# Routing work and layer 1's normalisation moved from VectorE to GpSimd, with the layer border reordered

**Profile.** The page is one execution under the profiler, slowest core; times in us unless marked ns, Lnnn a source line. Parts: engine busy times, 40 slices in busy tenths (PEclk is TensorE's granted clock), DMA queues, the critical chain, the costliest instruction groups (busy, mean ns, idle before and its releaser), DMA issues.

```text
span 826.9 us, 9595 instructions
## 1 busy us (share of the span) xinstructions
PE 730.9 (88%) x3328; PEld 476.8 (58%) x3328; DVE 522.5 (63%) x826; ACT 382.2 (46%) x663; POOL 404.8 (49%) x340
## 2 busy tenths in 40 slices
PE   3998898879998867789999996559899999998997
PEld 1654454445554534478889864326777556655665
DVE  7468998999999999819834357877577010002342
ACT  1443544244543622368764417645545565544321
POOL 1025597657988889955542235232016443455000
PEclk9998999999999989999999955688799999999999
DMA  8000002002200100685470041000000000000011
GB/s 327 1 0 1 0 2 101 1 1 75 99 17 17 63 13 20 161 200 167 138 228 5 1 158 27 0 1 1 1 1 1 0 1 1 0 1 1 25 39 39
DMA packets 25679, 40.00 MB, mean 48 GB/s; under 512 B 10840, under 2 KB 18904, under 8 KB 25184
## 3 DMA queue, kind: packets, MB, share of 16 engines
q1 hardware_dynamic: 23136, 35.16, 13.6%
q0 software_dynamic: 2496, 4.24, 1.5%
HBM read 31.45 MB, written 11.91 MB: 52 GB/s over the span
## 4 chain that ended last, share of the span: by engine, by line
PE 52%; DVE 33%; issue 6%; DMA 3%; POOL 3%; ACT 1%; SPq 1%; DVEq 0%; POOLq 0%; ACTq 0%
DVE ps L547 6%; DVE tK L554 6%; DVE tK L540 5%; PE ps L1201 5%; PE ps L1399 4%; PE state L1270 4%; PE state L1606 3%; PE state L1599 3%; PE state L1593 3%; PE ps L1615 3%; PE state L1655 3%; PE ps L1646 2%; DVE pred L594 2%; PE state L1644 2%; PE state L1348 2%
## 5 line engine op out<-in xcount | busy, mean ns | idle before, releaser
L1740 POOL TENSOR_TENSOR tI<-tJ,tDE 128x512 f32<-128x512 f32 x128 | 161.2, 1293 | 66.8 <-ACT tJ L923 66.3
L1270 PE MATMUL state<-tK,fx 128*128 128x512 f32 x256 | 130.1, 632 | 38.8 <-DVE tK L554 38.3
L923 ACT ACTIVATE tJ<-state 128x1024 f32<-128x1024 f32 x64 | 65.4, 1023 | 120.9 <-DVE tK L540 117.8
L1270 PEld LDWEIGHTS state<-tK,fx 128*128 128x128 f32 x256 | 46.6, 195 | 103.0 <-DVE tK L554 63.2
L1201 PE MATMUL ps<-tC,wt 128*128 128x512 f32 x192 | 98.4, 634 | 1.2 <-ACT tC L893 0.8
L540 DVE TENSOR_TENSOR tK<-state,tFG 128x1024 f32<-128x1024 f32 x62 | 75.3, 1215 | 11.8 <-PE state L1270 11.4
L547 DVE TENSOR_REDUCE ps<-tK 128x128 f32<-128x1024 f32 x64 | 78.4, 1225 | 1.1
L554 DVE TENSOR_TENSOR tK<-tFG,ps 128x1024 f32<-128x1024 f32 x64 | 77.8, 1215 | 1.1
L1284 PEld LDWEIGHTS ps<-fx,tI 128*128 128x128 f32 x512 | 57.7, 141 | 18.9 <-issue 16.4
L1820 POOL TENSOR_TENSOR tK<-tJ 128x512 f32<-128x512 f32 x28 | 34.6, 1266 | 62.0 <-PE ps L1615 54.4
L1284 PE MATMUL ps<-fx,tI 128*128 128x128 f32 x512 | 61.2, 273 | 2.0 <-ACT tFG L928 2.0
(11 more groups left out here) (272 smaller groups left out, 1464.2 us busy)
## 6 DMA issues: line engine op xcount, KB each, us to landing
tBH<-experts SPq DMA_DIRECT2D x12, 514.5 KB, 4.3
tDE<-experts SPq DMA_DIRECT2D x11, 514.5 KB, 4.5
xs<-blank SPq DMA_DIRECT2D x1, 2990.0 KB, 16.0
tBH<-xs SPq DMA_DIRECT2D x1, 2080.0 KB, 9.5
tA<-x SPq DMA_DIRECT2D x4, 512.0 KB, 6.7
tA<-x SPq DMA_DIRECT2D x1, 2048.0 KB, 7.6
tJ<-maps SPq DMA_DIRECT2D x2, 1024.0 KB, 10.0
tBH<-y SPq DMA_DIRECT2D x1, 2048.0 KB, 8.7
```

The costliest lines, as they stand in the source:

```text
L923: a.activation(copies[t % 2][:, hf * HALF:(hf + 1) * HALF], state[:, hf * HALF:(hf + 1) * HALF], ACT.Copy).then_inc(s(f"state_copied{hf}"), 1)
L1270: last = t_.matmul(state[:, c:c + SC], lhsT=F["nident"], rhs=outer[:, c:c + SC], start=False, stop=True, skip_group_check=True)
L1740: last = g.tensor_tensor(out, half(copies[t % 2], hf)[:, :, n * HD:(n + 1) * HD, :], q.unsqueeze(2).broadcast_to([P, H // 2, HD, HD]), ALU ...
```

**Starting point.**

| what | value |
|---|---|
| median of three runs | 825.53 us (825.43 to 829.59) |
| profiled execution, its own time | 828.68 us |
| its span | 826.9 us |
| busy: PE, DVE, ACT, POOL | 730.9, 522.5, 382.2, 404.8 us |
| token loop, 60 to 350 us: busy DVE | 269.9 us of 290 |
| scatter stretch, 200 to 350 us: busy POOL | 134.1 us of 150 |
| layer border, 509 to 598 us: busy PE, DVE, POOL | 66.2, 62.6, 19.1 us of 89 |

**Reference program.**

```python
xn = _layernorm(x)
x = x + _L0_attn_ref(xn, ...) + _L0_ffn_ref(xn, ...)
xn = _layernorm(x)
x = x + _L1_attn_ref(xn, ...) + _L1_ffn_ref(xn, ...)

def _L0_ffn_ref(...):                 # the routing in the token loop
    router_probs = jax.nn.softmax(xt @ Wr + br, axis=-1)
    gates = jnp.max(router_probs, axis=-1, keepdims=True)
    idx = jnp.argmax(router_probs, axis=-1)
    ...

def _L1_attn_ref(u, ...):             # the start of layer 1
    z = rmsnorm(u, pre_norm_w) @ in_proj_w.T
    z_pre = short_conv(z, K=3) + short_b
    x2, x1, v = jnp.split(z_pre, 3, axis=1)
    xv = x1 * v
    ...
```

**Change tried.** The routing of layer 0 is split: VectorE keeps the maxima, the comparisons, the scans and the expert numbers; GpSimd does the other elementwise steps; the late router logits are computed in step 1 and not in step 0. The 1e-6 on the norms is added by ScalarE. At the border the residual tiles are taken in another order over eight PSUM banks; mean and deviation of four tiles are made ahead of the other four; GpSimd normalises layer 1's tiles and makes the eight masked copies that ScalarE made (`enter`); VectorE has only taps there. The gate logits come after the loop over tiles, and the turning of gated tiles starts one round later.

```diff
+X1_ORDER = [NS - 1, 0, 1, NS - 2] + list(range(2, NS - 2))
+FIRST = 3
+GATED_AT = 6
+LATE_LOGITS = {(1, 0): (EARLY_LOGITS, 22), (1, 1): (22, T)}
...
             def norm_scales(g):
                 dve.wait_ge(s("norms_ready"), g + 1)
-                link(v.tensor_scalar(norms[:], norms[:], 1e-6, None, ALU.add))
                 v.reciprocal(norms[:], norms[:]).then_inc(s("scales_ready"), 1)
...
             def norm_roots(g):
-                a.activation(norms[:], norms[:], ACT.Sqrt).then_inc(s("norms_ready"), 1)
+                link(a.activation(norms[:], norms[:], ACT.Sqrt))
+                a.activation(norms[:], norms[:], ACT.Identity, bias=eps6).then_inc(s("norms_ready"), 1)
...
VectorE, route(t):
-                    v.tensor_tensor(m3[1], lg, over_e(top), ALU.subtract).then_inc(s("shifted"), 1)
-                    link(v.tensor_tensor(m3[0], m3[0], desc, ALU.mult))
-                    link(v.tensor_reduce(top, m3[1], AX.X, ALU.add))
-                elif t == 7:
+                elif t == 8:
+                    dve.wait_ge(s("route_pool"), 2)
                     dve.wait_ge(s("rows_ready"), 1)
                     v.reciprocal(rows3[:, :, P + 1], top).then_inc(s("gate_set"), 1)
...
GpSimd:
+            def over_experts(out, x, work, op):
+                link(g.tensor_tensor(work[:, :, 0:4], x[:, :, 0:4], x[:, :, 4:8], op))
+                link(g.tensor_tensor(work[:, :, 0:2], work[:, :, 0:2], work[:, :, 2:4], op))
+                return g.tensor_tensor(out, work[:, :, 0], work[:, :, 1], op)
+
+            def route(t):
+                if t == 3:
+                    pool.wait_ge(s("route_dve"), 1)
+                    g.tensor_tensor(m3[1], router, over_e(top), ALU.subtract).then_inc(s("shifted"), 1)
+                    g.tensor_tensor(m3[0], m3[0], desc, ALU.mult).then_inc(s("route_pool"), 1)
+                elif t == 6:
+                    pool.wait_ge(s("exp_ready"), 1)
+                    pool.wait_ge(s("onehot_ready"), 1)
+                    over_experts(top, m3[1], m3[3], ALU.add).then_inc(s("route_pool"), 1)
+                elif t == 9:
...
+                elif t == 12:
...
+                    g.tensor_copy(slot[:], top).then_inc(s("slots_ready"), 1)
...
VectorE, the border:
-            for n, i in enumerate(TURN_ORDER):
-                normalise(i, tA, tG).then_inc(s("xn_ready"), 1)
...
-                if n >= 3:
-                    gate_taps(n - 3)
-            for m in range(NS - 3, NS + 1):
+            dve.wait_ge(s("std_ready"), 7)
+            second_std(middle_tiles)
+            for m in range(NS + 1):
                 gate_taps(m)
...
GpSimd, the border:
+            for n in range(CH):
+                last = g.tensor_tensor(enter[:].rearrange("p (g a t) -> p g a t", g=NH, a=CH)[:, :, n, :], f3,
+                                       M["mask8"][:, n:n + 1].unsqueeze(2).broadcast_to([P, NH, T]), ALU.mult)
+            last.then_inc(s("enter_ready"), 1)
...
             for n, i in enumerate(TURN_ORDER):
+                pool.wait_ge(s("var_ready"), 5 if n < FIRST else 7)
+                for t in range(i * ST, (i + 1) * ST):
+                    last = g.tensor_scalar(tG[:, t * P:(t + 1) * P], tA[:, t * P:(t + 1) * P], mean[:, t:t + 1],
+                                           rstd[:, t:t + 1], ALU.subtract, ALU.mult)
+                last.then_inc(s("xn_ready"), 1)
+                pool.wait_ge(s("rstd2_ready"), 2 if n < FIRST else 3)
                 pool.wait_ge(s("xn_ready"), NS + n + 1)
                 g.tensor_tensor(tK[:, i * SC:(i + 1) * SC]...
...
+                if n >= GATED_AT - 1:
+                    gate_xv(n - GATED_AT + 1)
...
TensorE, after the loop over tiles:
+            pe.wait_ge(s("xnT_ready"), NS + NS)
+            gate_logits(0, T // 2)
+            turn_gated(NS - 4)
+            gate_logits(T // 2, T).then_inc(s("gate1_done"), 1)
             for i in range(NS - 3, NS):
                 turn_gated(i)
```

More of the change, by code:

```diff
@@ L235, in down_bank, with over_e, by_expert @@
             return ps[4][:] if i < NS - 1 else ps[0]
+        bt = brt[:].rearrange("p (t n) -> p t n", t=T)
+        m3 = [gates[:, n * T * E0:(n + 1) * T * E0].rearrange("p (t e) -> p t e", e=E0) for n in range(4)]
+        desc = F["descend"].unsqueeze(1).broadcast_to([P, T, E0])
+        top = small[:, 5 * T:6 * T]
+        def over_e(col):
+            return col.unsqueeze(2).broadcast_to([P, col.shape[1], E0])
+        router = bt[:, :, H:H + E0]
+        onehot, place = gates[:, 2 * T * E0:3 * T * E0], gates[:, 3 * T * E0:4 * T * E0]
+        def by_expert(tile):
+            return tile.rearrange("p (e t) -> p e t", t=T)
+        upto = gates[:, 0:T * E0]
+        ranks_sb = experts[0][:, 0:2 * T * E0]
+        before_t, before_p = ranks_sb[:, 0:T * E0], ranks_sb[:, T * E0:2 * T * E0]
+        count, ends, base = (small[:, 6 * T + n * E0:6 * T + (n + 1) * E0] for n in range(3))
+        passed = gates[:, 0:NT * E0].rearrange("p (j e) -> p j e", e=E0)
+        number = small[:, 7 * T:7 * T + NT]
         @block.sync
@@ L364, in invert_std, with second_var, second_std @@
                 link(v.reciprocal(r, r))
-            def second_var():
-                link(v.tensor_tensor(tmp1, rstd, rstd, ALU.mult))
-                v.tensor_tensor(var, var, tmp1, ALU.mult).then_inc(s("var_ready"), 1)
+            def second_var(tiles=all_tiles):
+                r, va, a1 = (tiles(x)[:, :, :, 0] for x in (rstd, var, tmp1))
+                link(v.tensor_tensor(a1, r, r, ALU.mult))
+                v.tensor_tensor(va, va, a1, ALU.mult).then_inc(s("var_ready"), 1)
+            def second_std(tiles):
+                r = tiles(rstd2)[:, :, :, 0]
+                v.reciprocal(r, r).then_inc(s("rstd2_ready"), 1)
             def early_stats(n):
@@ L393, in _ @@
             link(v.tensor_tensor(biasq[:], biasq[:], W["bqkv"], ALU.mult))
-            v.tensor_tensor(biasq[:], biasq[:], W["bconv"], ALU.add).then_inc(s("biasq_ready"), 1)
+            v.tensor_tensor(biasq[:], biasq[:], W["bconv"], ALU.add).then_inc(s("early_made"), 1)
             dve.wait_ge(s("xnT_ready"), 1)
@@ L398, in _ @@
                 last = v.tensor_copy(halo[:, t, :, 1:C], src[:, t, :, 0:C - 1])
-            last.then_inc(s("halo_ready"), 1)
+            last.then_inc(s("early_made"), 1)
             early_stats(PART_ORDER[2])
@@ L424, in _ @@
             correct(2)
[L426 to L432, removed]
             def take_logits(n):
@@ L440, in take_logits @@
                                 ALU.add).then_inc(s("logits_in"), 1)
[L442 to L453, removed]
             def route(t):
-                if t == 1:
-                    take_logits(1)
-                elif t == 2:
+                if t == 3:
                     dve.wait_ge(s("logits_in"), 2)
-                    link(v.tensor_reduce(top, lg, AX.X, ALU.max))
-                    v.tensor_tensor(m3[1], lg, over_e(top), ALU.subtract).then_inc(s("shifted"), 1)
-                    link(v.tensor_tensor(m3[0], lg, over_e(top), ALU.is_equal))
-                elif t == 3:
-                    link(v.tensor_tensor(m3[0], m3[0], desc, ALU.mult))
+                    link(v.tensor_reduce(top, router, AX.X, ALU.max))
+                    v.tensor_tensor(m3[0], router, over_e(top), ALU.is_equal).then_inc(s("route_dve"), 1)
+                elif t == 5:
+                    dve.wait_ge(s("std_ready"), 3)
+                    v.reciprocal(rstd2, rstd2).then_inc(s("rstd2_ready"), 1)
+                    dve.wait_ge(s("route_pool"), 1)
                     link(v.tensor_reduce(top, m3[0], AX.X, ALU.max))
@@ L484, in route @@
                 elif t == 9:
[L485 to L493, removed]
-                elif t == 11:
[L495 to L502, removed]
+                    v.tensor_tensor_scan(upto, G["reset"], before_t, 0.0, ALU.mult, ALU.add).then_inc(s("route_dve"), 1)
+                elif t == 11:
+                    dve.wait_ge(s("route_pool"), 3)
+                    v.tensor_tensor_scan(ends, G["reset"][:, 1:1 + E0], count, 0.0, ALU.mult, ALU.add).then_inc(s("route_dve"), 1)
+                    dve.wait_ge(s("route_dve"), 3)
+                elif t == 14:
+                    dve.wait_ge(s("slots_ready"), 1)
                     link(v.tensor_tensor(passed, ends.unsqueeze(1).broadcast_to([P, NT, E0]),
                                          G["tiles"].unsqueeze(2).broadcast_to([P, NT, E0]), ALU.is_le))
-                elif t == 14:
                     link(v.tensor_reduce(number, passed, AX.X, ALU.add))
@@ L563, in _ @@
                     spread_miss(t - 1, HI)
+                if t == 2:
+                    take_logits(1)
                 predict(t, LO)
@@ L598, in _ @@
                 dve.wait_ge(s("chained"), c + 1)
+            v.tensor_scalar(F["woT"], F["woT"], F["norm_w"], None, ALU.mult)
             dve.wait_ge(states_in, 16)
@@ L660, in _ @@
                 scale_o(n)
-            for i in range(NS):
```

(167 more changed lines are left out.)

28 lines of the change are left out of this document (5 added, 23 removed).

**Estimate beforehand.** VectorE was taken to set the token loop's pace, with GpSimd becoming the limit there while rows are scattered. 825.5 less 18 us in the loop and 11 us at the layer border gave about 797 us, from 786 to 809.

**After the run.** Faster: a run takes 2.6% less time than it did.

The kernel after takes 805.42 us (median of four runs, 803.39 to 806.95) where the kernel before took 825.89 us on the same chip: a ratio of 0.9741, with a 95% interval of 0.9704 to 0.9778, or 20.5 us less. The profiled execution has a span of 805.1 us against 826.9.

The account below looks back on a forecast made before the run.

Parts of the forecast that it names:

- The loop, predicted 18 us: Token loop: less work and waiting on VectorE, 23 us, of which 18 us are kept because GpSimd becomes the limit.
- The add of 1e-6: Token loop: eight adds go from VectorE to ScalarE, median 1.07 us, up to 3.3, some 10 us in all.
- fourteen instructions that left: Token loop: fourteen small routing instructions go from VectorE to GpSimd, at about 0.75 us each 10 us.
- the wait for GpSimd's rows: Token loop: VectorE's wait of 2.90 us before the gate's reciprocal falls away, as it asks one token step later.
- the deduction for GpSimd: Token loop while rows are scattered: GpSimd needs 8.5 us a step, VectorE about 8.1, so 18 of 23 us count.
- The border, predicted 11 us: Layer border: 11 us saved, the 7 us wait of TensorE for GpSimd's first gate product and some of the later one.
- the price of GpSimd's normalisation: Layer border: estimated from 1.25 us for 512 columns as 0.35 us for 128, 2.5 us a tile with second scaling.
- stays under the taps: Layer border: GpSimd's 2.5 us a tile stays under VectorE's taps, which run alone at 3.5 us a tile.
- from about where they began before: Layer border: VectorE's taps start about where they did before, as four tiles' statistics go ahead while GpSimd normalises three.
- The rival: Layer border: GpSimd normalisations of 128 columns over 2 us each, eight tiles outlast taps by 40 us, near 835 us; slower 0.02.

**Why the prediction was right on the whole, and wrong on the border.**

**The main cause.** The kernel is 20.5 us faster because VectorE's small instructions left the token loop. With the loop's part of the change alone the kernel took 800.94 us (0.9623 of the kernel before on that chip); with the border's part alone it took 834.68 us where the kernel before took 831.4 (1.0034, interval 1.0007 to 1.0062, so a little slower). VectorE sets the pace of the loop, and in the traces its last product starts at 320.8 us and not at 345.5.

The forecast, 797 us, missed by 8 us and not by more because its two errors have opposite signs: the loop gave 4.5 us more than was counted, the border 11 us less. That they cancel in part is luck.

**The loop, predicted 18 us, measured 22.5.** The mechanism held, and its parts had the right sizes. The add of 1e-6 was put at some 10 us, most of it waiting for GpSimd: moved alone to ScalarE it brought the loop's end forward by 10.8 us and the kernel from 831.85 to 819.14 us. In the traces 7.9 us of that had come through at the border's begin; another 4 us lie in the border, whose code was the same and where the granted clock of TensorE was higher (0.84 of full speed and not 0.76). The add lasted 0.22 us beside an idle GpSimd and 3.33 us where GpSimd was at work, and it ended 0.08 us behind GpSimd's last product. The Trainium skill, page "SBUF — State Buffer", section "SBUF: two separate sides", says that a VectorE instruction in a two-port mode and a GpSimd instruction lock a port pair that they share: the one that starts first has it for its whole length, and the other blocks. The trace agrees in that the add blocked; that it ran in such a mode no trace shows. The other 13.9 us of VectorE's 24.7 are the routing and the later logits together; fourteen instructions that left lasted 10.6 us, of which an estimated 5 us were waiting for GpSimd as in the add, and the wait for GpSimd's rows was 2.90. No run takes the routing and the logits apart.

The step that was mis-sized is the deduction for GpSimd. It was argued that GpSimd, with 8.5 us a step while it scatters, would become the limit and take back 5 us. GpSimd did go without a gap, at 34.1 us for four steps (212.86 to 246.94 us) against VectorE's 32.6. But it only fell behind. VectorE waited 6.3 us for TensorE's state in the whole loop (11.4 before) and, behind the loop's first step, 0.3 us for GpSimd, and the lag was paid once, at the end: GpSimd ended 8.0 us behind VectorE and not 5.8. The price was 2.2 us.

**The border, predicted 11 us, measured none.** In the traces it took, from layer 0's first output projection to the first product of the long convolution, 88.6 us before and 89.2 us after, at granted clocks of 0.76 and 0.79; the old border at 0.79, in the run with the loop's part alone, took 85.7. The step that failed is the price of GpSimd's normalisation, "0.35 us for 128, 2.5 us a tile". It was scaled down from a product of two tensors with 512 columns; the operation with a mean and a factor for each partition had no row. A nearer row was in the trace of the kernel before, GpSimd's product of 128 x 128 at 0.45 us (the last three numbers: us in all, mean ns, idle before). Below it all 32 normalisations of the kernel after (durations in ns, shortest, median, longest):

```profile
L1790 POOL TENSOR_TENSOR tC<-tC 128x128 f32<-128x128 f32 x1 | 0.5, 450 | 0.1
```

```profile
L1851 POOL TENSOR_SCALAR tFG<-tA,small x32: 786/796/811, 499.3 to 539.0; 128x128 f32<-128x128 f32 x32
```

At the product's 0.45 us a tile would have taken 2.8 us and stayed under the taps; one normalisation took 0.80 us. A tile takes GpSimd 4.3 us with the second scaling, 5.5 with a gate product, and TensorE waited 17.9 us for its tiles (9.5 for VectorE's before). The taps alone need 3.5 us a tile, so "stays under the taps" was false. With only a quarter of these instructions left in, the border fell from 89.2 to 78.9 us, at the same clock, and the kernel took 792.58 us (0.9524 of the kernel before on that chip). So three quarters of GpSimd's normalising are worth 10.3 us of the border. Even so the forecast gain did not show in full: 78.9 us are 6.8 us under the old border at the same clock, with 0.8 us of normalising a tile where the forecast had 1.4. This operation measured 0.80 us on GpSimd against 0.28 on VectorE (four in 1.11 us), a ratio of 2.8. The Trainium skill, page "GPSIMD Engine Reference", section "3.1 Elementwise — side-by-side cycle accounting", gives GpSimd about half of VectorE's speed for a sum of two tensors. What was measured here, of another operation and a smaller size, is worse than that.

The second part of that step, that the taps would begin "from about where they began before", failed too, and for the same reason at one remove: they began 30.5 us into the border and not 26.5. ScalarE takes the square roots for the second half's statistics only behind the third tile, which GpSimd delivers late, and VectorE stood 10.2 us for them. With the roots put behind the first tile the border was 84.2 us long. It got 5.0 us shorter and not 10.2, since GpSimd's tiles still come at 4.3 us; a part of the 5.0 can be the clock's (0.81 and not 0.79).

That VectorE is better left with the normalisation is shown only weakly: with it on VectorE, in the new order, the border was 86.2 us long at a clock of 0.78. The old border's code took 88.6, 85.7 and 84.4 us in three profiles (the kernel before, the loop's part alone, the 1e-6 alone), at granted clocks of 0.76, 0.79 and 0.84. So two profiles of the same code differ by up to 4.2 us, the longer one at the lower clock, and a difference of 3 us between two single profiles decides little. The 10.3 us from leaving three quarters out, at equal clocks, are well beyond that. The 86.2 us, and the 84.2 with the earlier roots at a clock of 0.81, are also not clearly less than the old border's 85.7 at 0.79 and 84.4 at 0.84: no run shows that the new order gains anything while some engine has all of the normalisation to do. VectorE's normalisation together with the earlier roots was not run, so that stays open.

**The rival** named for a slower kernel, a normalisation of over 2 us for 128 columns, had the right place and too large a price: it measured 0.80 us.

**What to carry to other kernels.**

On an engine that sets the pace, look for small instructions of one shape whose longest is many times their shortest: here that spread, 0.22 to 3.33 us, was a wait for GpSimd, and moving the seven adds of 1e-6 to ScalarE brought the loop's end forward by 10.8 of the 24.7 us. Before an operation is moved to a slower engine, find a row of that operation on that engine, in the size that will run: here 128 columns took 0.80 us where another operation's row, scaled down by size, had said 0.35, and the border gained nothing. An engine that lags behind the one that sets the pace can cost only its lag at the end: GpSimd, slower than VectorE by 1.5 us in four steps, cost 2.2 us in all.

**What the runs showed of the hardware that was not expected.**

GpSimd's operation with two scalars for each partition is dearer than its product of two tensors. In the kernel after, 128 elements took 0.80 us, and a product of the same size 0.45 to 0.62 us; products of 512 elements took mostly 1.04 to 1.30 us.

A VectorE instruction can stand through a whole series of GpSimd's. In the run with the 1e-6 moved alone, VectorE's scaling of a 128 x 128 weight at the loop's end began while GpSimd was at its last twelve products:

```profile
334.66 1.22 DVE L553 TENSOR_TENSOR tK<-tFG,ps 128x1024 f32<-128x1024 f32 x1
335.80 16.43 DVE L575 TENSOR_SCALAR fx<-fx 128x128 f32<-128x128 f32 x1
```
```profile
328.47 14.88 POOL L1739 TENSOR_TENSOR tI<-tJ,tDE 128x512 f32<-128x512 f32 x12
343.31 8.83 POOL L1764 TENSOR_TENSOR tA<-tA,wt 128x4096 f32<-128x4096 f32 x1
```

It took 16.43 us and ended at 352.23 us, 0.09 us behind GpSimd's last instruction, which ended at 352.14; it stood through the ends of seven of them. At the same place in the kernel before it took 1.04 us: there, too, GpSimd's products followed each other without a gap, but it ended 0.08 us behind the first of them that ended after its start. So it may or may not get its turn between one GpSimd instruction and the next, and no run shows what decides. VectorE next waited for a transfer until 359.63 us, so this cost nothing here; the whole change has this scaling later, behind the chain.
